# Finishing the last head group by query tile, with its own banks and copies, and adding both biases with one-row float32 matmuls

## The chip, the cores and the metric

The kernel runs on the eight cores of one Trainium2 chip. The sixteen sequences of the batch are split over the cores, two to each; the cores don't exchange anything. The metric is the device time of the slowest core in microseconds. Engine names are those of the profile: PE is TensorE, DVE VectorE, ACT ScalarE, POOL GpSimd, SP SyncE.

## The reference

For each of 16 sequences of 256 tokens with 128 features:

```python
xn = layernorm(x)
qkv = xn @ w_qkv.T + b_qkv             # 16 heads of 8 features; rope on q and k
scores = (q @ k.T) / sqrt(8)           # causal mask, softmax along the keys
o = (ex / (ex.sum(-1) + 1e-8)) @ v     # heads side by side: 128 features
s = o @ w_out.T + b_out
h = relu(xn @ Wq1.T + b1)              # Wq: weights quantised to -1, 0, 1
g = silu(h @ Wq2.T + b2)
out = x + s * g
```

All is float32. The change touches the two bias additions (b2 and b_out) and the last part of attention, projection and gate.

## The kernel before

A core has two sequences (b = 0, 1) of two token tiles of 128 (i = 0, 1), four token tiles in all. The sixteen heads of a sequence are taken in two groups of eight, so there are four head groups, n = 2b + m. A group has six units of work: for each parity jp of the heads, two units (kinds 0 and 1) with two heads each, keys in tile 0 and all 256 queries, and one unit (kind 2) with four heads, keys in tile 1 and queries in tile 1. That gives 24 units. A unit goes through these steps:

- `first_pass` (L343) on PE computes scores with queries on partitions and adds the causal mask with one bf16 matmul (`mask_bf` against `ident_bf`, L366). `maximum` (L699) on DVE takes the row maxima out of it.
- After a group's maxima, `shift` splits them, PE transposes them, and ACT or DVE places them beside q (`place_shift`).
- `second_pass` (L388) on PE computes the scores again with keys on partitions, maximum already taken off. `exponential` (L872) on ACT writes `probs`. `causal` (L1017) on POOL zeroes the entries above the diagonal by an affine select.
- `weigh` (L420) on PE multiplies with the values in 128x32 column tiles, four heads at once, and sums into the bank `pv[:, m]`. One extra column of the values holds ones, so the softmax sum comes with it.

For a whole group: `weighted_copy` (L742 on DVE, L878 on ACT) copies the sums to `oT`, `heads_to_tokens` (L455) transposes them into `tail`, `normalise_heads` (L751) divides by the sum, and for a sequence `heads_to_features` (L467) transposes back into `tail`, a copy to `onT` adds the value bias, `out_project` (L473) multiplies with w_out, and `gate` (L762) on DVE multiplies with the silu gate `gate2` and adds x. SP stores the result of each sequence with one DMA of 128 KB (L297).

All engines run programs written out in order by hand; semaphores set the waits. The main loop (L553) issues first_pass of unit `step` and second_pass of unit `step - 8`, and places the other work at set steps. The feed-forward matmuls (`feed_forward`, L507) stand in steps 16 to 19, one token tile each, and begin in step 16 with the b2 bias for all four tiles in the bank `tail`. Behind the loop PE has a list (L596 to L618) of the last units and the finish of both sequences, with `keep_warm` matmuls of 512 columns in the gaps, whose results nobody reads.

The biases b2 and b_out reach PE as follows: POOL splits the loaded row into three bf16 parts on three partitions of an otherwise zero tile (`split_biases`, L969, nine instructions ahead of the first `causal`), and PE adds them with a 128-row bf16 matmul of ones (L478, L515).

In the last group, `weigh_last` (L442) waits unit by unit for the selects of units 21, 22 and 23 and finishes the sums of all 256 queries in `pv`. The five steps behind it (copy, transposes, normalising, transposes, copy, projection, gate) each take both query tiles at once, and all of them use the bank `tail`.

## Time and profile before

| | us |
|---|---|
| Three timed runs, median (lowest to highest) | 65.33 (65.32 to 65.44) |
| Profiled execution, its own time | 64.72 |
| Its span, slowest core (all: 61.8 to 63.0) | 63.0 |
| PE busy | 51.7 (82%) |
| DVE busy | 38.4 (61%) |
| ACT busy | 39.2 (62%) |
| POOL busy | 36.6 (58%) |

The span is the time from the first to the last instruction of a core; the device time holds some 1.7 us more. A busy PE is not PE at its peak: a matmul's record holds its pass through the array, so the records of neighbours overlap, and what one matmul costs a row of them is the distance from its start to the next one's start. The mean granted TensorE clock of the cores was 0.98 to 1.00 of full speed. The shares of the chain of waits that ended last are PE 48%, ACT 24%, DVE 19%.

### The profile page before, as it was taken

To read this page: it belongs to the slowest core of one execution; us is meant where nothing else is said; L and a number is where in the kernel's file an instruction comes from. 1 tells how busy PE (TensorE), PEld (TensorE's weight loads), DVE (VectorE), ACT (ScalarE), POOL (GpSimd) and SP (SyncE) were. 2 spreads that over 40 slices of the span, in tenths; PEclk is the share of its full clock that TensorE was granted. 3 is DMA by queue.
4 is the path that set the end of the run, shared out by engine and by line. 5 is a ranking of instruction groups with operands and counts; after the bars stand their busy time and mean duration, and the time that the engine had idled before them with its cause. 6 is when DMAs were issued, how large, how long until landed. Compare 5 with 4: busy or idle time off the path is not lost.

```text
span 63.0 us, 1224 instructions; the slowest of 8 cores (61.8 to 63.0 us)
## 1 busy us (share of the span) xinstructions
PE 51.7 (82%) x444; PEld 30.0 (48%) x444; DVE 38.4 (61%) x88; ACT 39.2 (62%) x70; POOL 36.6 (58%) x75
## 2 busy tenths in 40 slices
PE   1999997879999984397879999999598597998600
PEld 0322674555574342285435685775463354644300
DVE  3766279697975677064699467457897213474340
ACT  0812768764245999999879673499996867500000
POOL 5847479906696349898999997011744636600000
PEclk9999999999999999999999999999999999999995
DMA  0782754900770000000059000000000000011002
GB/s 0 178 113 74 241 168 107 215 12 0 155 178 10 0 5 0 0 0 5 5 122 208 3 0 10 0 0 0 0 10 0 0 0 0 0 53 30 0 0 83
DMA packets 2396, 3.13 MB, mean 50 GB/s; under 512 B 317, under 2 KB 1494, under 8 KB 2390
## 3 DMA queue, kind: packets, MB, share of 16 engines
q1 hardware_dynamic: 2354, 3.02, 20.6%
q8 instruction: 3, 0.05, 0.3%
q10 hardware_dynamic: 36, 0.03, 0.3%
q14 instruction: 3, 0.02, 0.1%
HBM read 1.74 MB, written 0.26 MB: 32 GB/s over the span
## 4 chain that ended last, share of the span: by engine, by line
PE 48%; ACT 24%; DVE 19%; issue 3%; DVEq 0%; ACTq 0%
PE misc L309 8%; ACT placed L827 6%; PE pv L437 6%; ACT probs L875 5%; PE scores_q L365 5%; ACT hT_hi L852 4%; ACT hT L853 4%; PE scores_q L366 4%; PE scores_k L416 4%; DVE mneg L709 3%; DVE turned_lo L664 2%; PE scores_k L309 2%; PE tail L464 2%; DVE wabs L676 2%; PE scores_q L329 2%
## 5 line engine op out<-in xcount | busy, mean ns | idle before, releaser
L709 DVE TENSOR_REDUCE mneg<-scores_q 128x2 f32<-128x512 f32 (+1 forms) x24 | 16.3, 688 | 9.8 <-PE scores_q L366 9.8
L1024 POOL TENSOR_SCALAR_AFFINE_SELECT probs<-probs 128x256 f32<-128x256 f32 (+1 forms) x24 | 11.8, 503 | 9.5 <-ACT probs L875 9.2
L875 ACT ACTIVATE probs<-scores_k 128x512 f32<-128x512 f32 x22 | 12.6, 600 | 4.3 <-PE scores_k L416 4.0
L416 PE MATMUL scores_k<-placed 128*128 128x256 f16 (+1 forms) x58 | 8.5, 248 | 2.0 <-ACT placed L827 1.9
L309 PE MATMUL misc<-warm 128*128 128x512 bf16 x21 | 8.5, 506 | 1.3 <-DVE warm L622 1.3
L366 PE MATMUL scores_q<-mask_bf,ident_bf 128*128 128x256 bf16 (+1 forms) x24 | 7.5, 312 | 0.0
L827 ACT COPY placed<-misc 32x1024 f16<-32x1024 f16 x7 | 7.0, 1003 | 0.2
L416 PEld LDWEIGHTS scores_k<-placed 128*128 128x128 f16 x58 | 4.5, 98 | 4.6 <-ACT placed L827 2.4
L437 PE MATMUL pv<-probs,vaug 128*32 128x256 f32 (+1 forms) x112 | 6.0, 332 | 0.0
L365 PE MATMUL scores_q<-qk_stack,placed 128*128 128x256 f16 (+1 forms) x40 | 5.7, 246 | 0.0
L1015 POOL TENSOR_TENSOR hT_lo<-hT,hT_hi 128x512 f16<-128x512 f32 x4 | 4.6, 1156 | 0.0
L943 POOL MEMSET placed<- 128x512 f32 x8 | 3.8, 525 | 1.2 <-DVE xn L641 1.2
L309 PEld LDWEIGHTS misc<-warm 128*128 128x128 bf16 x21 | 2.4, 122 | 3.9 <-issue 2.6
L437 PEld LDWEIGHTS pv<-probs,vaug 128*32 128x32 f32 x112 | 2.9, 109 | 2.6 <-issue 0.6
L365 PEld LDWEIGHTS scores_q<-qk_stack,placed 128*128 128x128 f16 x40 | 3.2, 98 | 1.1 <-issue 0.3
L365 PE MATMUL scores_q<-qk_stack 32*128 32x256 f16 (+1 forms) x24 | 3.5, 245 | 0.2 <-ACT qk_stack L844 0.2
L1000 POOL TENSOR_TENSOR turn_a<-qk_biased,tables 128x256 f32<-128x256 f32 x2 | 1.8, 920 | 2.7 <-ACT qk_biased L866 2.7
L366 PEld LDWEIGHTS scores_q<-mask_bf,ident_bf 128*128 128x128 bf16 x24 | 2.3, 97 | 1.7 <-issue 1.3
L866 ACT ACTIVATE qk_biased<-pv,pack 128x256 f32<-128x256 f32 x4 | 1.7, 474 | 2.0 <-PE pv L329 2.0
L464 PE MATMUL tail<-ident,oT 128*128 128x128 f32 x8 | 1.7, 297 | 1.3 <-ACT oT L881 0.6
L1009 POOL TENSOR_TENSOR turned_lo<-turned,turned_hi 128x256 f16<-128x256 f32 x2 | 1.3, 670 | 2.3 <-ACT turned_hi L836 2.3
L309 PE MATMUL scores_k<-warm 128*128 128x512 bf16 x7 | 2.7, 379 | 0.0
(138 smaller groups left out, 104.9 us busy)
## 6 DMA issues: line engine op xcount, KB each, us to landing
placed<-qk_stack SPq DMA_DIRECT2D x8, 128.0 KB, 2.4
pack<-pack_in SPq DMA_DIRECT2D x1, 512.0 KB, 4.2
placed<-pattern_in SPq DMA_DIRECT2D x4, 128.0 KB, 2.6
pack<-pack_in SPq DMA_DIRECT2D x1, 258.0 KB, 3.9
xs<-x SPq DMA_DIRECT2D x2, 128.0 KB, 3.1
y<-res SPq DMA_DIRECT2D x2, 128.0 KB, 1.9
pack<-pack_in SPq DMA_DIRECT2D x1, 131.0 KB, 4.1
rope_rows<-rope_in ACTq DMA_DIRECT2D x1, 30.0 KB
```

The lines of the kernel that those rows point to most:

```text
L309: nc.tensor.matmul(bank, warm[:, 0:bank.shape[0]], warm[:, :], start=True, stop=True)
L365: nc.tensor.matmul(blocks[:, i, keys], q[:, g, queries], k[:, g, keys], start=i == 0, stop=False)
L366: nc.tensor.matmul(blocks[:, :, queries], ident_bf[:, :], mask_bf[:, :].unsqueeze(1).broadcast_to([P, heads, P]), start=False, stop=True). ...
L416: mm = nc.tensor.matmul(keys_bank(unit)[:, wide * i:wide * (i + 1)], k[:, g, keys], q[:, g, queries], start=True, stop=True)
L437: mm = nc.tensor.matmul(bank[QUAD * g:QUAD * (g + 1), P * tile:S], values_of(T * b + tile, h, jp), p, start=tile == 0 and jp == 0, stop=ti ...
L464: mm = nc.tensor.transpose(tail[:, P * i:P * (i + 1)], oT[:, n, P * i:P * (i + 1)], ident)
L709: nc.vector.tensor_reduce(dst, src, axis=AX_X, op=ALU.max, negate=True).then_inc(max_ready, 1)
L827: nc.scalar.copy(placed[other:other + QUAD, b, jp, m, :, :], misc[own:own + QUAD, :].bitcast(F16)[:, 0:S].unsqueeze(1).broadcast_to([QUAD, ...
L875: nc.scalar.activation(probs[:, n, u // 3, KINDS[u % 3], :], keys_bank(unit), ACT.Exp, scale=SCALE).then_inc(exp_ready, 1)
L943: pool.memset(placed[:, b, jp, m, :, :].rearrange("p g s -> p (g s)").bitcast(F32), 0.0).then_inc(placed_cleared, 1)
L1015: pool.tensor_tensor(hT_lo[:, f, :], hT[:, f, :], hT_hi[:, f, :], ALU.subtract).then_inc(h_lo_ready, 1)
L1024: nc.gpsimd.affine_select(out=view, in_=view, pattern=[[0, heads], [1, P]], compare_op=ALU.is_ge, fill=0.0, base=0, channel_multiplier=-1) ...
```

## The change

- **Biases.** `split_biases` and its tiles go. Both biases are added with a matmul whose operands are one row each: `ones[0:1, :]` and the loaded `bias_rows`, in float32.
- **Masks.** Units 22 and 23 get the causal mask by PE: a bf16 mask matmul is added to `second_pass`, and POOL's select goes for these two.
- **Order on PE behind the loop.** second_pass(23) and weigh(3, 0) come ahead of heads_to_features(0), which now writes `misc`, and heads_to_tokens(2) waits for `onorm_ready` instead of the gate. `weigh_last` becomes `add_last_sums(3)` and `(4)`, key tile 0 alone. Key tile 1 of the last four heads (unit 23) is added later, by `add_last_unit`, straight into the token layout of query tile 1 (`pv[:, 0]`), on top of the transposed sums that `last_heads_to_tokens` writes there.
- **Banks.** `open_last_projection` writes b_out into two half banks of `scores_q`, one per query tile; `out_project(0)` uses `scores_k`; the last transposes use `misc` and `pv[:, 1]`.
- **By query tile.** normalise, transpose, copy, projection and gate of the last sequence run once per query tile with 128 columns. Batch 0's copy to `onT` moves from ACT to DVE; the two copies of the last sequence move from DVE to ACT. DVE's order becomes: normalise_heads(1), weighted_copy(2), features_copy(0), normalise_heads(2), weighted_copy(3), normalise_last(0), gate(0), normalise_last(1), last_gate(0), last_gate(1).
- **Stores.** Sequence 1 is stored in two halves of 64 KB, the first by SP, the second by ACT.
- **Warm matmuls.** In the tail two remain, of five.

The diff without the declarations and without most of the body of `split_biases`:

```diff
 MASKED = -1e30
 KINDS = (0, 1, 2)
 LAG = 8
+MASKED_BY_PE = 22
 PACKS = 3
 WEIGHTS, LATE = 1, 2
 VALUES_STEP = 2
@@ -103,11 +104,6 @@
...
@@ -294,10 +287,11 @@
             place_stacks(0)
             place_stacks(1)
             results = out.rearrange("b (i p) d -> b p i d", p=P)
-            for b in range(NB):
-                sp.wait_ge(res_ready, b + 1)
-                sp.dma_start(results[b], res[:, b, :].rearrange("p (i d) -> p i d", i=T)).then_inc(stored, 16)
-            sp.wait_ge(stored, 16 * NB)
+            sp.wait_ge(res_ready, 1)
+            sp.dma_start(results[0], res[:, 0, :].rearrange("p (i d) -> p i d", i=T)).then_inc(stored, 16)
+            sp.wait_ge(res_ready, 2)
+            sp.dma_start(results[1][:, 0, :], res[:, 1, 0:P]).then_inc(stored, 16)
+            sp.wait_ge(stored, 32)
 
         @block.tensor
         def _(pe):
@@ -411,10 +405,14 @@
                 wide = 512 // heads
                 keys = slice(0, P) if kind < 2 else slice(P, S)
                 queries = slice(S - wide, S)
+                masked = unit >= MASKED_BY_PE
                 for i in range(heads):
                     g = 2 * kind + i if kind < 2 else i
                     mm = nc.tensor.matmul(keys_bank(unit)[:, wide * i:wide * (i + 1)], k[:, g, keys], q[:, g, queries],
-                                          start=True, stop=True)
+                                          start=i == 0 or not masked, stop=not masked)
+                if masked:
+                    mm = nc.tensor.matmul(keys_bank(unit).rearrange("p (h q) -> p h q", h=heads)[:, :, 0:P], mask_bf[:, :],
+                                          ident_bf[:, :].unsqueeze(1).broadcast_to([P, heads, P]), start=False, stop=True)
                 mm.then_inc(second_ps, 1)
 
             def weigh(n, jp):
@@ -439,18 +437,38 @@
                 if jp == 1:
                     mm.then_inc(pv_ps, 1)
 
-            def weigh_last(n):
-
-                b, m = n // 2, n % 2
-                bank = pv[:, m, 0:S]
-                for step, (tile, places) in enumerate(((0, range(0, 2)), (0, range(2, 4)), (1, range(G)))):
-                    pe.wait_ge(causal_ready, NU * n + 4 + step)
-                    for g in places:
-                        p = probs[:, n, 1, g // 2, S * (g % 2):S * (g % 2 + 1)] if tile == 0 else probs[:, n, 1, 2, P * g:P * (g + 1)]
-                        mm = nc.tensor.matmul(bank[QUAD * g:QUAD * (g + 1), P * tile:S],
-                                              values_of(T * b + tile, head_of(2 * m + 1, g), 1), p,
-                                              start=False, stop=tile == 1)
-                mm.then_inc(pv_ps, 1)
+            def add_last_sums(u):
+
+                n, b, unit = NG - 1, NB - 1, NU * (NG - 1) + u
+                if unit < MASKED_BY_PE:
+                    pe.wait_ge(causal_ready, unit + 1)
+                else:
+                    pe.wait_ge(exp_ready, unit + 1)
+                for i in range(2):
+                    mm = nc.tensor.matmul(pv[QUAD * (2 * (u - 3) + i):QUAD * (2 * (u - 3) + i + 1), 1, 0:S],
+                                          values_of(T * b, head_of(3, 2 * (u - 3) + i), 1),
+                                          probs[:, n, 1, u - 3, S * i:S * (i + 1)], start=False, stop=True)
+                if u == 4:
+                    mm.then_inc(pv_ps, 1)
+
+            def last_heads_to_tokens():
+
+                pe.wait_ge(oT_ready, NG)
+                pe.wait_ge(onorm_ready, NG - 1)
+                for i in range(T):
+                    mm = nc.tensor.matmul((tail[:, 0:P], pv[:, 0, 0:P])[i], oT[:, NG - 1, P * i:P * (i + 1)], ident,
+                                          start=True, stop=i == 0)
+                    if i == 0:
+                        mm.then_inc(o_ps, 1)
+
+            def add_last_unit():
+
+                pe.wait_ge(exp_ready, LAST)
+                for g in range(G):
+                    mm = nc.tensor.matmul(pv[:, 0, SLOT * (2 * g + 1):SLOT * (2 * g + 2)],
+                                          probs[:, NG - 1, 1, 2, P * g:P * (g + 1)],
+                                          vaug[:, NT - 1, 2 * head_of(3, g) + 1, :], start=False, stop=g == G - 1)
+                mm.then_inc(o_ps, 1)
 
             def heads_to_tokens(n):
                 pe.wait_ge(oT_ready, n + 1)
@@ -459,7 +477,7 @@
                 if n % 2 == 1:
                     pe.wait_ge(onorm_ready, n)
                 elif n >= 2:
-                    pe.wait_ge(sg_ready, n // 2)
+                    pe.wait_ge(onorm_ready, n)
                 for i in range(T):
                     mm = nc.tensor.transpose(tail[:, P * i:P * (i + 1)], oT[:, n, P * i:P * (i + 1)], ident)
                 mm.then_inc(o_ps, 1)
@@ -467,20 +485,37 @@
             def heads_to_features(b):
                 pe.wait_ge(onorm_ready, 2 * (b + 1))
                 for i in range(T):
-                    mm = nc.tensor.transpose(tail[:, P * i:P * (i + 1)], onorm[:, b, i, :], ident)
+                    mm = nc.tensor.transpose(misc[:, P * i:P * (i + 1)], onorm[:, b, i, :], ident)
                 mm.then_inc(onT_ps, 1)
 
             def out_project(b):
 
-                if b == 0:
-                    pe.wait_ge(pack_loaded[LATE], 16)
-                pe.wait_ge(onT_ready, b + 1)
-                nc.tensor.matmul(tail[:, 0:S], ones_bf[:, :], bias_parts[:, 1:2, :].broadcast_to([P, T, D]),
+                pe.wait_ge(exp_ready, LAST - 1)
+                pe.wait_ge(onT_ready, 1)
+                bank = second_bank[:, 0, :]
+                nc.tensor.matmul(bank[:, 0:S], ones[0:1, :], bias_rows[:, D:2 * D].unsqueeze(1).broadcast_to([1, T, D]),
                                  start=True, stop=False)
                 for i in range(T):
-                    mm = nc.tensor.matmul(tail[:, P * i:P * (i + 1)], onT[:, b, P * i:P * (i + 1)], wout,
+                    mm = nc.tensor.matmul(bank[:, P * i:P * (i + 1)], onT[:, b, P * i:P * (i + 1)], wout,
                                           start=False, stop=i == T - 1)
                 mm.then_inc(proj_ps, 1)
+
+            def open_last_projection():
+
+                pe.wait_ge(exp_ready, LAST - 2)
+                for i in range(T):
+                    nc.tensor.matmul(first_bank[:, i, 0:P], ones[0:1, :], bias_rows[:, D:2 * D], start=True, stop=False)
+
+            def last_to_features(i):
+
+                pe.wait_ge(onorm_ready, NG + i)
+                nc.tensor.transpose((misc[:, 0:P], pv[:, 1, 0:P])[i], onorm[:, 1, i, :], ident).then_inc(onT_ps, 1)
+
+            def last_projection(i):
+
+                pe.wait_ge(onT_ready, 2 + i)
+                nc.tensor.matmul(first_bank[:, i, 0:P], onT[:, 1, P * i:P * (i + 1)], wout, start=False, stop=True
+                                 ).then_inc(proj_ps, 1)
 
             def values():
 
@@ -510,9 +545,8 @@
                     pe.wait_ge(h_lo_ready, FB)
                     pe.wait_ge(weights_ready, 2)
                     pe.wait_ge(v_ready, 1)
-                    pe.wait_ge(ones_bf_made, 1)
-                    pe.wait_ge(bias_ready, 3)
-                    nc.tensor.matmul(tail[:, :], ones_bf[:, :], bias_parts[:, 0:1, :].broadcast_to([P, NT, D]),
+                    pe.wait_ge(bias_loaded, 16)
+                    nc.tensor.matmul(tail[:, :], ones[0:1, :], bias_rows[:, 0:D].unsqueeze(1).broadcast_to([1, NT, D]),
                                      start=True, stop=False)
                 for f in range(FB):
                     for k, part in enumerate((hT_hi, hT_lo)):
@@ -604,18 +638,22 @@
             second_pass(21)
             weigh(2, 1)
             second_pass(22)
+            second_pass(23)
+            weigh(3, 0)
             heads_to_features(0)
-            second_pass(23)
+            heads_to_tokens(2)
+            add_last_sums(3)
+            add_last_sums(4)
+            open_last_projection()
             out_project(0)
-            weigh(3, 0)
-            heads_to_tokens(2)
-            weigh_last(3)
-            keep_warm(2)
-            heads_to_tokens(3)
-            keep_warm(2)
-            heads_to_features(1)
-            keep_warm(1)
-            out_project(1)
+            last_heads_to_tokens()
+            add_last_unit()
+            keep_warm(1, second_bank[:, 1, :])
+            last_to_features(0)
+            keep_warm(1, second_bank[:, 1, :])
+            last_to_features(1)
+            last_projection(0)
+            last_projection(1)
 
         @block.vector
         def _(dve):
@@ -746,7 +784,7 @@
 
             def features_copy(b):
                 dve.wait_ge(onT_ps, b + 1)
-                dve.tensor_scalar(onT[:, b, :], tail[:, 0:S], bv, None, ALU.add).then_inc(onT_ready, 1)
+                dve.tensor_scalar(onT[:, b, :], misc[:, 0:S], bv, None, ALU.add).then_inc(onT_ready, 1)
 
             def normalise_heads(n):
                 dve.wait_ge(o_ps, n + 1)
@@ -764,7 +802,7 @@
                 dve.wait_ge(proj_ps, b + 1)
                 if b == 0:
                     dve.wait_ge(gate_ready, 1)
-                nc.vector.scalar_tensor_tensor(sg[:, b, :], tail[:, 0:S], 0.5, gate2[:, S * b:S * (b + 1)],
+                nc.vector.scalar_tensor_tensor(sg[:, b, :], second_bank[:, 0, 0:S], 0.5, gate2[:, S * b:S * (b + 1)],
                                                ALU.mult, ALU.mult).then_inc(sg_ready, 1)
                 dve.wait_ge(sg_ready, b + 1)
                 dve.tensor_tensor(res[:, b, :], sg[:, b, :], xs[:, T * b:T * (b + 1), :].rearrange("p i d -> p (i d)"),
@@ -791,16 +829,37 @@
                     nc.vector.scalar_tensor_tensor(gate2[:, :], th[:, :], 1.0, tail[:, :], ALU.add, ALU.mult
                                                    ).then_inc(gate_ready, 1)
 
+            def normalise_last(i):
+
+                heads = (tail[:, 0:P], pv[:, 0, 0:P])[i].rearrange("p (n w) -> p n w", w=SLOT)
+                inverse = linv[:, NG - 1, 8 * i:8 * (i + 1)]
+                dve.wait_ge(o_ps, NG + i)
+                nc.vector.reciprocal(inverse, heads[:, :, DK]).then_inc(inverse_ready, 1)
+                dve.wait_ge(inverse_ready, NG + i)
+                dve.tensor_tensor(onorm[:, 1, i, D // 2:D].rearrange("p (h d) -> p h d", d=DK), heads[:, :, 0:DK],
+                                  inverse.unsqueeze(2).broadcast_to([P, 8, DK]), ALU.mult).then_inc(onorm_ready, 1)
+
+            def last_gate(i):
+
+                tokens = slice(P * i, P * (i + 1))
+                dve.wait_ge(proj_ps, 2 + i)
+                nc.vector.scalar_tensor_tensor(sg[:, 1, tokens], first_bank[:, i, 0:P], 0.5,
+                                               gate2[:, S + P * i:S + P * (i + 1)], ALU.mult, ALU.mult).then_inc(sg_ready, 1)
+                dve.wait_ge(sg_ready, 2 + i)
+                dve.tensor_tensor(res[:, 1, tokens], sg[:, 1, tokens], xs[:, T + i, :], ALU.add).then_inc(res_ready, 1)
+
             shift_last(1)
             place_shift(3, 1)
             normalise_heads(1)
             weighted_copy(2)
-            gate(0)
+            features_copy(0)
             normalise_heads(2)
             weighted_copy(3)
-            normalise_heads(3)
-            features_copy(1)
-            gate(1)
+            normalise_last(0)
+            gate(0)
+            normalise_last(1)
+            last_gate(0)
+            last_gate(1)
 
         @block.scalar
         def _(act):
@@ -879,10 +938,6 @@
 
                 act.wait_ge(pv_ps, n + 1)
                 nc.scalar.activation(oT[:, n, :], pv[:, n % 2, 0:S], ACT.Identity, bias=sum_eps).then_inc(oT_ready, 1)
-
-            def features_copy(b):
-                act.wait_ge(onT_ps, b + 1)
-                nc.scalar.activation(onT[:, b, :], tail[:, 0:S], ACT.Identity, bias=bv).then_inc(onT_ready, 1)
 
             for step in range(1, LAST):
                 if HIDDEN_STEP <= step < HIDDEN_STEP + FB:
@@ -915,11 +970,15 @@
             exponential(16)
             exponential(17)
             weighted_copy(1)
-            for unit in range(18, 22):
+            for unit in range(18, LAST):
                 exponential(unit)
-            features_copy(0)
-            exponential(22)
-            exponential(23)
+            for i in range(T):
+                act.wait_ge(onT_ps, 2 + i)
+                nc.scalar.activation(onT[:, 1, P * i:P * (i + 1)], (misc[:, 0:P], pv[:, 1, 0:P])[i], ACT.Identity, bias=bv
+                                     ).then_inc(onT_ready, 1)
+            act.wait_ge(res_ready, 3)
+            act.dma_start(out.rearrange("b (i p) d -> b p i d", p=P)[1][:, 1, :], res[:, 1, P:S]).then_inc(late_stored, 16)
+            act.wait_ge(late_stored, 16)
 
         @block.gpsimd
         def _(pool):
@@ -966,26 +1025,6 @@
                 pool.wait_ge(vaug_made, NT)
                 pool.memset(vaug[:, :, 1:2 * H + 1:2, DK:DK + 1], 1.0).then_inc(vaug_made, 1)
 
-            def split_biases():
-
-                pool.memset(ones_bf[:, :], 1.0).then_inc(ones_bf_made, 1)
-                pool.memset(bias_parts[:, :, :].rearrange("p w d -> p (w d)"), 0.0).then_inc(bias_cleared, 1)
-                pool.wait_ge(bias_loaded, 16)
-                pool.wait_ge(bias_cleared, 1)
-                part = [bias_parts[QUAD * k:QUAD * k + 1, :, :].rearrange("p w d -> p (w d)") for k in range(3)]
...
             def low_x(b):
                 pool.wait_ge(xnT_ready, b + 1)
                 pool.wait_ge(xnT_hi_ready, b + 1)
@@ -1032,8 +1071,7 @@
             low(0)
             low(1)
             clear_placed(1)
-            split_biases()
-            for unit in range(LAST):
+            for unit in range(MASKED_BY_PE):
                 causal(unit)
                 if 1 <= unit < 1 + FB:
                     low_h(unit - 1)
```

## Rows read from the trace of the kernel before

**Rows 1.** the chain of waits in order of time, core 0: start, length, what.

```profile
36.84 0.28 PE tail L515
...
40.14 0.60 ACT probs L875
```

**Rows 2.** stretches, core 0: length, PE, PEld, DVE, ACT, POOL busy; granted clock.

```profile
36.00:40.00 4.00, 4.00 (x55) 2.86 (x53) 2.60 (x6) 1.75 (x3) 2.98 (x6) 1.00 0.02 4
...
56.00:60.00 4.00, 3.03 (x26) 1.29 (x14) 1.84 (x6) 0.00 (x0) 0.00 (x0) 1.00 0.11 33
```

**Rows 3.** PE in order of time, 13.5 to 18.8 us: start, length, instruction.

```profile
14.82 0.38 PE L309 MATMUL scores_k<-warm 128*128 128x512 bf16 x1
15.13 0.39 PE L365 MATMUL scores_q<-qk_stack 32*128 32x256 f16 x2
15.45 0.28 PE L366 MATMUL scores_q<-mask_bf,ident_bf 128*128 128x256 bf16 x1
...
15.78 1.03 PE L329 MATMUL pv<-xnT,pack 128*128 128x256 f32 x4
16.74 0.39 PE L365 MATMUL scores_q<-qk_stack 32*128 32x128 f16 x4
```

**Rows 4.** PE in order of time around the feed-forward's first matmul.

```profile
36.73 0.39 PE L515 MATMUL tail<-bias_parts,ones_bf 128*128 128x512 bf16 x1
36.95 0.22 PE L519 MATMUL tail<-w2q,hT_hi 128*128 128x128 f16 x1
```

**Rows 5.** PE in order of time, the tail.

```profile
52.31 0.39 PE L416 MATMUL scores_k<-placed 128*128 128x256 f16 x2
52.54 0.38 PE L470 MATMUL tail<-ident,onorm 128*128 128x128 f32 x2
52.76 0.39 PE L416 MATMUL scores_k<-placed 128*128 128x128 f16 x4
...
53.69 0.61 PE L481 MATMUL tail<-pack,onT 128*128 128x128 f32 x4
54.23 0.86 PE L437 MATMUL pv<-probs,vaug 128*32 128x256 f32 x16
55.02 0.44 PE L464 MATMUL tail<-ident,oT 128*128 128x128 f32 x2
55.38 0.86 PE L450 MATMUL pv<-probs,vaug 128*32 128x256 f32 x16
```

**Rows 6.** DVE in order of time, the tail.

```profile
52.45 0.48 DVE L745 TENSOR_SCALAR oT<-pv,pack 128x256 f32<-128x256 f32 x1 [1.79 <-PE pv L437]
...
57.33 0.26 DVE L754 RECIPROCAL linv<-tail 128x16 f32<-128x16 f32 x1 [0.53 <-PE tail L464]
57.62 0.29 DVE L757 TENSOR_TENSOR onorm<-tail,linv 128x128 f32<-128x128 f32 x1
...
59.75 0.42 DVE L767 SCALAR_TENSOR_TENSOR sg<-tail,gate 128x256 f32<-128x256 f32 x1 [0.82 <-PE tail L481]
60.21 0.42 DVE L770 TENSOR_TENSOR res<-sg,xs 128x256 f32<-128x256 f32 x1
```

**Rows 7.** ACT in order of time, the tail.

```profile
51.41 1.09 ACT L875 ACTIVATE probs<-scores_q 128x512 f32<-128x512 f32 x2 [0.52 <-PE scores_q L416]
52.96 0.47 ACT L885 ACTIVATE onT<-tail,pack 128x256 f32<-128x256 f32 x1 [0.46 <-PE tail L470]
```

**Rows 8.** POOL in order of time: split_biases, the last low_h, late selects.

```profile
29.18 0.39 POOL L986 CAST bias_parts<-bias_second 1x256 bf16<-1x256 f32 x1
...
35.52 1.15 POOL L1015 TENSOR_TENSOR hT_lo<-hT,hT_hi 128x512 f16<-128x512 f32 x1
...
52.08 1.00 POOL L1024 TENSOR_SCALAR_AFFINE_SELECT probs<-probs 128x512 f32<-128x512 f32 x2 [0.71 <-ACT probs L875]
```

**Rows 9.** the last store: its issue on SP, and the landing of both stores.

```profile
60.66 0.40 SPq L299 DMA_DIRECT2D y<-res  x1
...
DMA to landing us min/median/max: 1.9/1.9/2.0
```

More of the change, by code:

```diff
@@ L105, in attention_ffn_gate @@
         place = sb("place", [P, P], F16)
-        ones_bf = sb("ones_bf", [P, P], BF16)
-        bias_parts = sb("bias_parts", [P, 2, D], BF16)
-        bias_first = sb("bias_first", [1, 2 * D])
-        bias_second = sb("bias_second", [1, 2 * D])
-        bias_middle = sb("bias_middle", [1, 2 * D], BF16)
         warm = sb("warm", [P, 512], BF16)
@@ L173, in attention_ffn_gate @@
         stored = sem("stored")
+        late_stored = sem("late_stored")
         warm_made = sem("warm_made")
@@ L187, in attention_ffn_gate @@
         place_made = sem("place_made")
-        ones_bf_made = sem("ones_bf_made")
-        bias_cleared = sem("bias_cleared")
-        bias_split = sem("bias_split")
-        bias_ready = sem("bias_ready")
         ident_made = sem("ident_made")
@@ L967, in clear_vaug @@
                 pool.memset(vaug[:, :, 1:2 * H + 1:2, DK:DK + 1], 1.0).then_inc(vaug_made, 1)
-            def split_biases():
-                pool.memset(ones_bf[:, :], 1.0).then_inc(ones_bf_made, 1)
-                pool.memset(bias_parts[:, :, :].rearrange("p w d -> p (w d)"), 0.0).then_inc(bias_cleared, 1)
-                pool.wait_ge(bias_loaded, 16)
-                pool.wait_ge(bias_cleared, 1)
-                part = [bias_parts[QUAD * k:QUAD * k + 1, :, :].rearrange("p w d -> p (w d)") for k in range(3)]
-                pool.tensor_copy(part[0], bias_rows[:, :]).then_inc(bias_ready, 1)
-                pool.wait_ge(bias_ready, 1)
-                pool.tensor_tensor(bias_first[:, :], bias_rows[:, :], part[0], ALU.subtract).then_inc(bias_split, 1)
-                pool.wait_ge(bias_split, 1)
-                pool.tensor_copy(bias_middle[:, :], bias_first[:, :]).then_inc(bias_split, 1)
-                pool.wait_ge(bias_split, 2)
-                pool.tensor_copy(part[1], bias_middle[:, :]).then_inc(bias_ready, 1)
-                pool.wait_ge(bias_ready, 2)
-                pool.tensor_tensor(bias_second[:, :], bias_first[:, :], bias_middle[:, :], ALU.subtract).then_inc(bias_split, 1)
-                pool.wait_ge(bias_split, 3)
-                pool.tensor_copy(part[2], bias_second[:, :]).then_inc(bias_ready, 1)
-                pool.wait_ge(bias_ready, 3)
             def low_x(b):
```

## The prediction

> **What bounds the kernel now.** I read the chain of waits first. For some five microseconds before 40.1 us it runs on PE, through the b2 bias matmul of the feed-forward (L515) [rows 1], and the stretches say the same: PE is busy 4.00 of 4.00 us from 36 to 40, at full granted clock [rows 2]. Whatever PE does more in step 16 is therefore paid in full: ACT's exponential at 40.14 waits for PE [rows 1], and the chain then runs over ACT, DVE and PE without a pause to the end. Next I read PE, DVE and ACT in order of time for the last ten microseconds, because the change rewrites that part. From 52.31 PE alternates with one other engine: score passes, bias and projection of batch 0, sums, and then the ladder of batch 1 (copy, transposes, reciprocal, product, transposes, copy, projection, gate), each step 256 columns wide [rows 5 to 7]. The last result is written at 60.63, its store is issued at 60.66 and lands 1.9 us later [rows 6, 9]; the span ends at 63.0. The profiled execution took 64.72 us, 0.61 under the median of 65.33; I work out a difference on its trace and add it to the median.
>
> **Step 16: the b2 bias.** Before: one bf16 matmul over 512 columns, started at 36.73, the next at 36.95: 0.22 us of PE [rows 4]. After: one-row float32 over 512 columns. No one-row float32 matmul stands in the trace. The nearest row in type is the q/k projection: four records (two matmuls of 256 float32 columns) from 15.78 to 16.74, 0.96 us, with the step into the 32-row matmul behind them [rows 3]; without that step of about 0.1 it is 0.86 for 512 columns, two records per matmul. The nearest row in shape is the 32-row pass: its two matmuls of 256 columns take 0.32 (15.13 to 15.45), the same pair on 128 rows 0.23 (52.31 to 52.54), and the 512-column warm matmul ahead of it takes 0.31 (14.82 to 15.13) where 512 columns take 0.22 [rows 3 to 5]. So going into a short-row tile and coming back costs 0.09 each. Bounds for the new matmul: 0.22 (a one-row operand is as cheap as bf16) and 0.86 + 0.18 = 1.04. I take 1.04, since it is float32 and nothing in the rows makes fewer rows stream faster. Loss: 1.04 - 0.22 = 0.82, bounds 0 and 0.82, all on the path.
>
> The Trainium skill, TensorEngine Tiling (Array Packing), section Key Properties, states that changing the tiling mode, not just the tile, drains TensorE. The trace agrees with its 0.09 per change. Without any drain the loss of this step would be 0.64 and the forecast below some 0.4 lower.
>
> **POOL.** split_biases goes: its last copy ends at 29.57 [rows 8], and the causal selects stand behind it. Without it the selects can follow their exponentials at once, but the last consumer is low_h(3), done at 36.67, just as PE comes to L515 after its own unbroken row of work [rows 1, 8]. PE gains nothing before 36.7, and later POOL is idle between selects. Value 0, bounds -0.2 (less sharing beside DVE's maxima) and 0.
>
> **The tail, on the axis of before (the 0.82 is added at the end).** PE in order, by its starts [rows 5]:
> - second_pass(22) at 52.31: 0.22 and a 256-column mask 0.11, to 52.64. second_pass(23): 0.22 and a 512-column mask 0.22, to 53.08. The exponentials of 20 and 21 end at 52.50 [rows 7]; 22 can start at 52.83 instead of 53.3 and 23 ends about 53.9. The masks cost PE 0.33 and take two selects off the way; the copy of onT leaves ACT's queue.
> - weigh(3,0): select 20 and 21 end at 53.08 [rows 8], so no wait. Into column tiles 0.09 (the four records at 53.69 are worth 0.45, the next start is 0.54 later), then 0.79: 53.96. Before it started at 54.23, so here 1.06 is gained.
> - heads_to_features(0): 0.22 (52.54 to 52.76): 54.18. heads_to_tokens(2): 0.36 (55.02 to 55.38): 54.54. It no longer waits for the gate.
> - add_last_sums, first key tile: of the 0.79 of a whole weigh the second tile is a third of 0.64 streamed: 0.58, to 55.12, results at 55.15. Exponential 22 is long done.
> - open_last_projection: two float32 matmuls of 128 columns, 0.45 (the pair of L481 at 53.69, and 256 float32 columns of [rows 3] are 0.43): 55.57. out_project(0): one-row float32 over 256 columns 0.43, out of the short tile 0.10, projection 0.45: 56.55.
>
> Meanwhile DVE: features_copy(0) from 54.4 to 54.8 (a 256-column copy is 0.48 [rows 6]), normalise_heads(2) to 55.35, weighted_copy(3) to 55.86. Its oT is ready 0.7 before PE asks for it at 56.55: in the new order PE, not the copy, is late. That is where the one-row float32 matmuls hurt a second time: 0.45 + 0.43 + 0.10 against 0.11 for a bf16 bias.
>
> From there the ladder by query tile. Half-width prices, worked out from the 256-column ones by taking half of the part that grows with the columns: reciprocal 0.25 (0.26), product 0.23 (0.29), gate product 0.29 (0.42), addition 0.29 (0.42) [rows 6], ACT's copy 0.36 (0.47) [rows 7].
> - Token transpose of tile 0: 0.22 and some 0.16 to the result: 56.93. DVE reciprocal and product, with 0.03 between: 57.46.
> - add_last_unit: eight float32 records at 0.11: PE is done at 57.85, result 58.0.
> - gate(0) on DVE stands ahead of normalise_last(1): 0.42 + 0.03 + 0.42: 58.35. So tile 1, ready at 58.0, waits 0.35. normalise_last(1): 58.87.
> - Transpose 59.19, ACT's copy 59.57, last_projection(1) 0.44: 60.01. last_gate(0) holds DVE to 60.06. last_gate(1): 0.29 + 0.04 + 0.29: 60.70.
>
> Before: 60.63. The tail alone: +0.07. What was gained by weighing early (1.06) is spent on the masks, two opened banks, float32 biases and the queueing of two gates. Bounds: -0.7 (below) and +0.4.
>
> **The stores.** Half of batch 1 goes out early from SP, the other half, 64 KB, from ACT's queue. The issue takes 0.40 and the landing 1.9 [rows 9] for twice the bytes; I take -0.10, bounds -0.3 and +0.1. The Trainium skill, DMA: Bandwidth & Descriptors, on the roughly 2 us fixed cost, puts most of it in the write receipt, and not in bytes; the trace's 1.9 us for 128 KB is in keeping with it. By that rule this term would be 0 and the forecast 0.1 higher.
>
> **Sum.** +0.82 + 0.07 - 0.10 = +0.79: 65.5 on the profiled execution's scale, 65.33 + 0.79 = 66.1 against the median.
>
> **Rivals.**
> *One-row float32 is as cheap as bf16 (the other side).* Streaming, not rows, sets the time in every row I have, but none has one row in float32. If it went at the bf16 price, step 16 would lose nothing; open_last_projection would cost 0.11 and the bias 0.11, with no change of tile, and PE would reach last_heads_to_tokens at 55.79, 0.76 earlier, just when oT is ready. The same ladder ends at 59.94, so -0.69 - 0.10 = -0.79: 64.5. It decides for faster when 512 one-row columns cost less than about 0.5: both step 16 and the tail hold 512 of them, so the total is 2 x (price - 0.22) + 0.28 for the changes of tile - 0.79. For it: nothing but the lack of a row. Against it: [rows 3].
> *Cover.* The loss in step 16 is partly absorbed, for instance because POOL's earlier selects take waits out between 40 and 50 us, and the tail saves 0.2 by shorter turns between DVE and PE. Then +0.2: 65.5. For it: the chain in that stretch passes through short operations beside POOL. Against it: PE at 4.00 of 4.00 [rows 2].
> *The clock.* PE idles 0.8 us before the last transpose, with one warm matmul per gap where two stand now. Should the granted clock fall to 1.2 GHz, PE's remaining pieces (transpose 0.32, projection 0.44) grow by about half: +0.4: 66.5. Against it: the stretch from 56 to 60, where PE is busy 3.03 of 4.00, still has it at 1.00 [rows 2].
>
> **How the numbers follow.** My forecast 0.60; cheap one-row 0.12; cover 0.15; clock 0.13. A difference of 0.2%, 0.13 us, is about what a measurement can tell. Faster: the cheap one-row case and a little of cover, 0.13. Same: over half of cover's lower part, 0.10. Slower: 0.77. The range of 8 in 10: from 65.3 (cover's lower end, the tail at its better bound) to 66.6 (clock).
>
> **What would show it.** The b2 bias: two records, and the next start about 1.0 us later; if 0.2, the first rival. The stretch around it slides back by about 0.8 and stays so up to second_pass(22). In the tail: exponential 22 and 23 following at once; DVE idle before normalise_last(0), waiting for PE; normalise_last(1) right behind gate(0); the last result about 8.4 us after second_pass(22) starts. If last_heads_to_tokens waits for oT rather than for PE, my account of the tail is wrong; if the slide is absorbed by 45 us, that of step 16.

## The result and the profile after

The changed kernel is slower: 65.46 us median (65.00 to 66.11, 20 runs) against 64.83 (64.10 to 65.51, 20 runs), ratio 1.0131, 95% interval 1.0098 to 1.0164. At 64.83 that is +0.85 us, 0.64 to 1.06; the difference of the two medians is 0.63. The forecast was +0.79. The profiled execution took 65.32 us with a span of 63.6, against 64.72 and 63.0: +0.60.

Medians in this document hold all executions, while a ratio leaves out those more than 1.5% above the kernel's fastest, here eight of the kernel before (65.24 us and more) but only two of the changed one (66.02 and 66.11). So this ratio is too large. The twelve quickest executions of each kernel average 64.68 us before and 65.35 after, a difference of 0.67, and this is the figure to hold against the traces; the last section shows why twelve.

PE in order of time, core 6 of the changed kernel (start, length, instruction). The first two rows answer [rows 4], the others [rows 5]:

```profile
36.67 1.12 PE L549 MATMUL tail<-bias_rows,ones 1*128 1x512 f32 x2
37.72 0.23 PE L553 MATMUL tail<-w2q,hT_hi 128*128 128x128 f16 x1
...
53.10 0.39 PE L411 MATMUL scores_k<-placed 128*128 128x256 f16 x2
...
53.97 0.86 PE L435 MATMUL pv<-probs,vaug 128*32 128x256 f32 x16
...
55.34 0.64 PE L448 MATMUL pv<-probs,vaug 128*32 128x256 f32 x8
55.91 0.71 PE L507 MATMUL scores_q<-bias_rows,ones 1*128 1x128 f32 x4
56.46 0.59 PE L496 MATMUL scores_k<-bias_rows,ones 1*128 1x256 f32 x2
56.98 0.71 PE L499 MATMUL scores_k<-pack,onT 128*128 128x128 f32 x4
57.53 0.39 PE L459 MATMUL tail<-ident,oT 128*128 128x128 f32 x2
...
57.98 0.96 PE L468 MATMUL pv<-vaug,probs 128*128 128x16 f32 x8
58.79 0.38 PE L303 MATMUL scores_k<-warm 128*128 128x512 bf16 x1
```

The b2 bias now holds PE from 36.67 to 37.72, 1.05 us, two records instead of one. It starts where it did before (36.73 on the core of [rows 4]), and second_pass(22) starts at 53.10 instead of 52.31. From the bias to second_pass(22) it is 16.43 us, before 15.58. I call these 0.85 us the slide.

DVE in order of time in the same tail, to be held against [rows 6]:

```profile
56.12 0.47 DVE L783 TENSOR_SCALAR oT<-pv,pack 128x256 f32<-128x256 f32 x1
57.95 0.21 DVE L837 RECIPROCAL linv<-tail 128x8 f32<-128x8 f32 x1 [1.36 <-PE tail L459]
58.20 0.22 DVE L839 TENSOR_TENSOR onorm<-tail,linv 128x64 f32<-128x64 f32 x1
58.34 0.41 DVE L805 SCALAR_TENSOR_TENSOR sg<-scores_k,gate 128x256 f32<-128x256 f32 x1
...
59.13 0.20 DVE L837 RECIPROCAL linv<-pv 128x8 f32<-128x8 f32 x1
...
60.96 0.29 DVE L846 SCALAR_TENSOR_TENSOR sg<-scores_q,gate 128x128 f32<-128x128 f32 x1
61.28 0.29 DVE L849 TENSOR_TENSOR res<-sg,xs 128x128 f32<-128x128 f32 x1
```

The copy of the last sums, weighted_copy(3), ends at 56.59 and then DVE is idle for 1.36 us, waiting for PE's transposes at L459. PE is the one that is late, with the opened banks (L507, L496) in its row. The last result is done at 61.57. From the start of second_pass(22) to there it is 8.47 us; before, from 52.31 to 60.63, 8.32. I call this the tail below. It is the same to 0.02 us on all eight cores of each kernel, and so is the distance from the bias to second_pass(22). Both tell variants apart better than the device times, which spread over 1 us and more.

The last stores of the changed kernel: the issue on ACT in order of time, and the time to landing of each store (the last row answers [rows 9]):

```profile
61.61 0.38 ACTq L980 DMA_DIRECT2D y<-res  x1
```

```profile
y<-res SPq DMA_DIRECT2D x1, 128.0 KB, 1.9
y<-res SPq DMA_DIRECT2D x1, 64.0 KB, 1.6
y<-res ACTq DMA_DIRECT2D x1, 64.0 KB, 1.6
```

Half the bytes land in 1.6 us instead of 1.9, and from the last result to the end of the span it is 2.0 us (61.57 to 63.6) instead of 2.4 (60.63 to 63.0).

The account of the traces: +0.85 between the bias and second_pass(22), +0.15 in the tail, -0.34 behind it, together +0.66. This agrees with the 0.67 between the twelve quickest of each, and lies at the lower end of the interval of the ratio. (The profiled spans differ by 0.60 and not 0.66 because the bias starts 0.06 earlier on core 6.)

### The profile page after: what moved, and what is told of

Same layout as the page of the kernel before. It is cut to its first block, busy times and chain, and to the rows that moved or that the text cites. A ratio compares the mean times of both kernels' runs of the same rounds, so it can differ in the third digit from the quotient of the medians.

```text
span 63.6 us, 1231 instructions; the slowest of 8 cores (62.6 to 63.6 us)
## 1 busy us (share of the span) xinstructions
PE 52.7 (83%) x450; PEld 31.4 (49%) x450; DVE 38.5 (60%) x92; ACT 39.4 (62%) x71; POOL 32.3 (51%) x65
## 4 chain that ended last, share of the span: by engine, by line
PE 41%; ACT 24%; DVE 18%; DMA 8%; issue 3%; SPq 1%; DVEq 0%; ACTq 0%
DMA pack<-pack_in 8%; ACT placed L886 6%; PE pv L435 6%; ACT probs L934 5%; PE scores_q L359 5%; ACT hT_hi L911 4%; PE scores_k L411 4%; ACT hT L912 4%; PE scores_q L360 4%; DVE mneg L747 3%; PE scores_k L303 2%; DVE turned L696 2%; DVE wabs L714 2%; PE scores_q L323 2%; PE tail L553 2%
## 5 line engine op out<-in xcount | busy, mean ns | idle before, releaser
L1063 POOL TENSOR_SCALAR_AFFINE_SELECT probs<-probs 128x256 f32<-128x256 f32 (+1 forms) x22 | 10.9, 503 | 13.1 <-ACT probs L934 12.8
L303 PE MATMUL misc<-warm 128*128 128x512 bf16 x16 | 6.0, 482 | 1.3 <-DVE warm L660 1.3
L303 PEld LDWEIGHTS misc<-warm 128*128 128x128 bf16 x16 | 1.8, 120 | 3.3 <-issue 2.1
L303 PE MATMUL scores_k<-warm 128*128 128x512 bf16 x9 | 3.4, 378 | 0.0
L323 PE MATMUL scores_q<-xnT,pack 128*128 128x256 f32 x8 | 2.0, 388 | 0.8 <-DMA pack<-pack_in 0.8
```

Of the source, the lines that this page charges most:

```text
L303: nc.tensor.matmul(bank, warm[:, 0:bank.shape[0]], warm[:, :], start=True, stop=True)
L323: mm = nc.tensor.matmul(qk_bank(b, side)[:, S * swapped:S * (swapped + 1)], wqk[:, 2 * side + swapped, :], xnT[:, b, :], start=True, stop= ...
L1063: nc.gpsimd.affine_select(out=view, in_=view, pattern=[[0, heads], [1, P]], compare_op=ALU.is_ge, fill=0.0, base=0, channel_multiplier=-1) ...
```

## Experiments

Every ratio is to the kernel before on the same chip, with its 95% interval. For each run the three stretches of its trace (bias to second_pass(22), tail, and what is behind it) add up to a difference that lies in the interval of its ratio.

**One edit to the kernel before: a float32 one-row bias in step 16.**

```diff
-                    pe.wait_ge(ones_bf_made, 1)
-                    pe.wait_ge(bias_ready, 3)
-                    nc.tensor.matmul(tail[:, :], ones_bf[:, :], bias_parts[:, 0:1, :].broadcast_to([P, NT, D]),
+                    pe.wait_ge(bias_loaded, 16)
+                    nc.tensor.matmul(tail[:, :], ones[0:1, :], bias_rows[:, 0:D].unsqueeze(1).broadcast_to([1, NT, D]),
```

> The kernel before with one edit: the b2 bias of step 16 comes from a one-row float32 matmul; everything else, the POOL splitting included, stays. Theory A (my prediction: PE has no slack in step 16, the matmul costs 1.05 instead of 0.22): the start of second_pass(22) moves from 52.3 to 53.1, and the kernel takes 0.8 us more than before, ratio 1.012. Theory B (part of the slide in the changed kernel comes from elsewhere, such as POOL's new timing, or it is absorbed without the new tail): at most +0.3 us, ratio under 1.005.

Measured: ratio 1.0144 (1.0086 to 1.0203), 65.63 against 64.77. PE in order of time, core 1:

```profile
36.73 1.12 PE L514 MATMUL tail<-bias_rows,ones 1*128 1x512 f32 x2
...
53.16 0.39 PE L416 MATMUL scores_k<-placed 128*128 128x256 f16 x2
```

The bias starts at 36.73 as before, and second_pass(22) 16.43 us later, to the hundredth the distance of the changed kernel. So the whole slide ahead of the tail is this one matmul, and POOL's new timing (its splitting is still in this run) neither adds nor gives anything. The matmul alone makes the kernel at least as slow as the whole change does. Theory A holds, B falls.

**The changed kernel with b2 back in bf16.** split_biases is put back, and the b2 matmul reads its parts; the edit above in reverse.

> The changed kernel with the b2 bias back to the bf16 matmul of split parts (POOL splits again); the float32 one-row bias of the projections, the new order and the split stores stay. Theory A: the slide of 0.8 before the tail is gone, the tail costs +0.15 and the last store gives back 0.35: 0.2 us under before, ratio 0.997 (0.993 to 1.001). Theory C (the new order itself is what is slow, and step 16 counts for little): still 0.5 us over before, ratio 1.008.

Measured: ratio 1.0006 (0.9967 to 1.0044). The slide is gone: on all eight cores second_pass(22) starts 15.58 or 15.59 us behind the bias, as before, and the tail is the 8.47 of the changed kernel (8.46 to 8.48). The device time is where it was before. The traces' account would be -0.19 (tail +0.15, stores -0.34), 0.997, which the interval holds; it holds no change as well.

**All biases in bf16: the new order alone.**

```diff
-                nc.tensor.matmul(bank[:, 0:S], ones[0:1, :], bias_rows[:, D:2 * D].unsqueeze(1).broadcast_to([1, T, D]),
+                nc.tensor.matmul(bank[:, 0:S], ones_bf[:, :], bias_parts[:, 1:2, :].broadcast_to([P, T, D]),
...
-                    nc.tensor.matmul(first_bank[:, i, 0:P], ones[0:1, :], bias_rows[:, D:2 * D], start=True, stop=False)
+                    nc.tensor.matmul(first_bank[:, i, 0:P], ones_bf[:, :], bias_parts[:, 1, :], start=True, stop=False)
```

> The changed kernel with all biases from bf16 matmuls of split parts: the order and banks of the change alone. Theory A: in the tail two opened banks fall from 0.55 to 0.11 us and the bias of batch 0 from 0.5 to 0.11, so PE reaches last_heads_to_tokens about 0.9 earlier, where the copy oT is just ready, and the last result comes about 0.8 us earlier than in the run with only b2 in bf16: ratio to before 0.985 (0.981 to 0.990). Theory C (the DVE order, two gates in a row and the copies, sets the end): within 0.2 us of the run with b2 alone, ratio 0.995 or more.

Measured: ratio 0.9869 (0.9804 to 0.9933), 63.75 against 64.77. PE in order of time, core 3, and then DVE:

```profile
52.29 0.39 PE L420 MATMUL scores_k<-placed 128*128 128x256 f16 x2
...
55.11 0.28 PE L516 MATMUL scores_q<-bias_parts,ones_bf 128*128 128x128 bf16 x2
55.23 0.27 PE L505 MATMUL scores_k<-bias_parts,ones_bf 128*128 128x256 bf16 x1
55.34 0.61 PE L508 MATMUL scores_k<-pack,onT 128*128 128x128 f32 x4
55.85 0.49 PE L468 MATMUL tail<-ident,oT 128*128 128x128 f32 x2
```

```profile
55.32 0.47 DVE L793 TENSOR_SCALAR oT<-pv,pack 128x256 f32<-128x256 f32 x1
56.37 0.21 DVE L847 RECIPROCAL linv<-tail 128x8 f32<-128x8 f32 x1 [0.58 <-PE tail L468]
...
57.54 0.20 DVE L847 RECIPROCAL linv<-pv 128x8 f32<-128x8 f32 x1
...
59.69 0.29 DVE L859 TENSOR_TENSOR res<-sg,xs 128x128 f32<-128x128 f32 x1
```

The two opened banks cost 0.12 instead of 0.55 and the bias of batch 0 0.11 instead of 0.52. PE is free for the transposes (L468) at 55.85, just behind the copy, which ends at 55.79: here the first rival's picture of the tail has come true, by bf16 rather than by cheap float32. The last result is done at 59.98, the tail is 7.69 us, 0.63 shorter than before and 0.78 shorter than in the changed kernel. The new order with its stores is good for nearly one microsecond (0.63 + 0.34). The one-row float32 matmuls cost more than that: 0.85 ahead of the tail and 0.78 in it. Theory C falls. Which part of the order gives the 0.63 (PE's list, the split by query tile, the copies moved between DVE and ACT, the fewer warm matmuls) was not taken apart, but for the steps varied below.

**The first gate cut in two.** On top of the run before, on DVE:

```diff
+            gate_product(0)
             normalise_last(0)
-            gate(0)
+            gate_add(0)
             normalise_last(1)
```

> The changed kernel with all biases in bf16 and, on DVE, gate(0) cut in two: its product runs ahead of normalise_last(0), in the time in which DVE waits for the transposes, its addition behind it. Theory A: normalise_last(1) no longer waits for a whole gate; the last result comes 0.4 us earlier than with the gate whole: ratio to before 0.979 (0.974 to 0.984). Theory D (the wait is only moved: PE's last unit, done no earlier, then sets it): 0.1 us or less gained, ratio as in the run before this one.

Measured: ratio 0.9886 (0.9825 to 0.9948), not to be told from 0.9869. DVE in order of time, core 2, where second_pass(22) starts at 52.30:

```profile
55.99 0.42 DVE L815 SCALAR_TENSOR_TENSOR sg<-scores_k,gate 128x256 f32<-128x256 f32 x1 [0.20 <-PE scores_k L508]
56.38 0.21 DVE L850 RECIPROCAL linv<-tail 128x8 f32<-128x8 f32 x1
...
57.40 0.21 DVE L850 RECIPROCAL linv<-pv 128x8 f32<-128x8 f32 x1 [0.22 <-PE pv L477]
...
59.56 0.29 DVE L862 TENSOR_TENSOR res<-sg,xs 128x128 f32<-128x128 f32 x1
```

The product runs in the gap ahead of normalise_last(0) and delays nothing. But the reciprocal of tile 1 starts at 57.40 instead of 57.54: it now waits 0.22 for PE's last unit. The tail is 7.55, a gain of 0.14, not of 0.4. Theory D, nearly in full.

**The b2 bias in float32 on 128 rows.** The changed kernel, with

```diff
-                    nc.tensor.matmul(tail[:, :], ones[0:1, :], bias_rows[:, 0:D].unsqueeze(1).broadcast_to([1, NT, D]),
+                    nc.tensor.matmul(tail[:, :], ones[:, :], bias_full[:, :].unsqueeze(1).broadcast_to([P, NT, D]),
```

where POOL clears `bias_full` and copies the row into its first partition.

> The changed kernel with the b2 bias still in float32 but on 128 rows: a zeroed tile with the bias in row 0 against a full tile of ones. Same columns, same type, no short-row tile. Theory E (streaming of float32 sets the price, and the change of tile adds 0.09 each way): the matmul takes 0.86 to 0.88 us to the next start instead of 1.05, and the tail starts 0.18 earlier than in the changed kernel. Theory F (the short row has nothing to do with it, all of the 1.05 is float32): 1.05 again. Theory G (one row was cheaper to stream and the change of tile dearer): over 1.1.

Measured: ratio 1.0053 (1.0009 to 1.0098). PE in order of time, core 2:

```profile
37.09 1.08 PE L552 MATMUL tail<-bias_full,ones 128*128 128x512 f32 x2
38.01 0.22 PE L556 MATMUL tail<-w2q,hT_hi 128*128 128x128 f16 x1
```

From start to start 0.92 us, against 1.05 on one row and 0.22 in bf16. So float32 costs 0.70 of the 0.83, and the short row 0.13: theory E in kind, with the change of tile at 0.13 for both ways and not 0.18, and float32 at 0.92 and not 0.86. The tail is the 8.47 of the changed kernel, and second_pass(22) starts 16.28 us behind the bias, 0.15 less than in the changed kernel. By the trace this makes +0.70 + 0.15 - 0.34 = +0.51 against the kernel before, a ratio of 1.008, which the interval holds.

**One store for sequence 1.** The changed kernel, with the two halves as one DMA of 128 KB on SP behind the last result, and ACT's store gone.

```diff
-            sp.wait_ge(res_ready, 2)
-            sp.dma_start(results[1][:, 0, :], res[:, 1, 0:P]).then_inc(stored, 16)
+            sp.wait_ge(res_ready, 3)
+            sp.dma_start(results[1], res[:, 1, :].rearrange("p (i d) -> p i d", i=T)).then_inc(stored, 16)
```

> The changed kernel with sequence 1 stored by one DMA of 128 KB from SP, behind the last result. Theory H (the halves are what shortens the end: 1.6 us to landing instead of 1.9, and an end on ACT that is no later than one on SP): from the last result to the end of the span 2.3 instead of 2.0, the kernel 0.3 us slower than the changed one, ratio to before 1.017. Theory I (the halves gain nothing, the span ends by something else): as the changed kernel, ratio 1.013, and 2.0 again.

Measured: ratio 1.0149 (1.0104 to 1.0193), which alone can't be told from 1.0131. In order of time, SP of core 4:

```profile
61.63 0.40 SPq L293 DMA_DIRECT2D y<-res  x1
```

Its last result is done at 61.61 and the span ends at 63.9: 2.3 us, against 2.0 with the halves and 2.4 before. The landing is 1.9 again. Theory H by the trace, at about 0.3 us; the device times are too coarse to confirm it. The queue is not the reason: in the changed kernel SP's half landed in 1.6 us as ACT's did. A half has half the bytes and also half the rows of 512 bytes; the runs do not tell these two apart.

**The last unit ahead of the transposes.** All biases in bf16; PE adds unit 23 into a bank that a matmul of zeros has opened, then come the transposes of both query tiles and the projection of batch 0. On DVE:

```diff
             normalise_last(0)
-            gate(0)
             normalise_last(1)
+            gate(0)
```

and on PE:

```diff
-            out_project(0)
-            last_heads_to_tokens()
             add_last_unit()
-            keep_warm(1, second_bank[:, 1, :])
+            last_heads_to_tokens()
+            out_project(0)
             last_to_features(0)
```

> All biases in bf16, and the last unit is added ahead of the transposes of the last sums, in the time in which PE has the copy oT to wait for; projection of batch 0 behind them; on DVE both normalise_last ahead of gate(0). If the wait of the last DVE steps for add_last_unit (0.81 us of PE between two dependent steps) is what kept the split gate from gaining more than 0.14: the last result comes 7.1 to 7.3 us after the start of second_pass(22) (7.69 with all biases in bf16 alone, 7.55 with the gate split), ratio to before about 0.980. If DVE's own work sets the end (two normalisings, a gate of 256 and two of 128 columns in a row), 7.5 or more and a ratio of 0.986.

Measured: ratio 0.9774 (0.9720 to 0.9827), 63.64 against 64.83. In the profiled execution the clock of core 5 fell for a while at mid-kernel (last section), so its span is not used; the tail is the same on all its cores. PE and then DVE, core 5:

```profile
52.98 0.39 PE L420 MATMUL scores_k<-placed 128*128 128x256 f16 x2
...
55.98 1.02 PE L478 MATMUL pv<-vaug,probs 128*128 128x16 f32 x8
56.84 0.47 PE L468 MATMUL tail<-ident,oT 128*128 128x128 f32 x2
...
57.48 0.61 PE L508 MATMUL scores_k<-pack,onT 128*128 128x128 f32 x4
57.93 0.27 PE L521 MATMUL misc<-ident,onorm 128*128 128x128 f32 x1
```

```profile
57.35 0.21 DVE L846 RECIPROCAL linv<-tail 128x8 f32<-128x8 f32 x1 [0.86 <-PE tail L468]
...
58.13 0.42 DVE L814 SCALAR_TENSOR_TENSOR sg<-scores_k,gate 128x256 f32<-128x256 f32 x1
...
60.04 0.29 DVE L858 TENSOR_TENSOR res<-sg,xs 128x128 f32<-128x128 f32 x1
```

The last result is done at 60.33, the tail is 7.35. That is between the two expectations, 0.34 under the run with all biases in bf16. Both normalisings now follow each other. What is left is DVE: it is nearly without a gap from 57.35 on, and its wait has moved to the front, where the transposes start at 56.84, since the last unit takes longer than the copy that it was to fill.

**The same with the masks of units 22 and 23 on POOL.**

```diff
-MASKED_BY_PE = 22
+MASKED_BY_PE = 24
...
-                pe.wait_ge(exp_ready, LAST)
+                pe.wait_ge(causal_ready, LAST)
```

> As the run before, with the masks of units 22 and 23 back on POOL as affine selects and the two mask matmuls gone from PE. If the masks on PE cost their 0.33 on the path, as my working says, everything behind them starts 0.33 earlier and the last result comes 0.3 earlier, ratio 0.975. If the selects come late for add_last_sums (the exponential of 22, then 0.41 us of POOL) or for add_last_unit (0.64), the gain is eaten: the sums wait for POOL, and the time is the same as with PE's masks or longer.

Measured: ratio 0.9749 (0.9701 to 0.9797), 63.17 against 64.83. PE, POOL and DVE in order of time, core 5:

```profile
52.18 0.61 PE L420 MATMUL scores_k<-placed 128*128 128x256 f16 x6
52.73 0.86 PE L444 MATMUL pv<-probs,vaug 128*32 128x256 f32 x16
...
54.10 0.64 PE L457 MATMUL pv<-probs,vaug 128*32 128x256 f32 x8
...
54.85 1.02 PE L478 MATMUL pv<-vaug,probs 128*128 128x16 f32 x8
```

```profile
53.28 1.12 POOL L1092 TENSOR_SCALAR_AFFINE_SELECT probs<-probs 128x256 f32<-128x256 f32 x2 [0.34 <-ACT probs L943]
```

```profile
58.91 0.29 DVE L858 TENSOR_TENSOR res<-sg,xs 128x128 f32<-128x128 f32 x1
```

weigh(3,0) starts 0.55 behind second_pass(22) instead of 0.87. The selects end at 54.40, and the last unit starts at 54.85: they are in time. The tail is 7.02 (52.18 to 59.20), 0.33 shorter: PE's masks cost what they hold PE for. The intervals of the two ratios overlap; that this is the better of the two rests on the trace.

This version is faster than both kernels of the case: 1.30 us under before in the tail, and 0.34 behind it, together 1.64; measured, 2.5% or 1.6 us.

## The prediction, point by point

- **PE has no slack in step 16, and the one-row float32 matmul costs 1.04.** Right: 1.05, and the edit alone moves the tail by 0.85. Its parts were shared out a little wrong: 0.92 for float32 and 0.13 for the short row, where I had 0.86 and 0.18. The Trainium skill's rule that a change of tiling mode drains TensorE (TensorEngine Tiling (Array Packing), Key Properties) agrees with these rows in sign: the one-row matmul takes 0.13 us more than the one on 128 rows.
- **POOL's splitting gives nothing.** Right: 16.43 us from the bias to second_pass(22) with it and without it.
- **PE's order up to add_last_sums.** Right to 0.01: moved by the 0.79 by which second_pass(22) starts later here (53.10 and 52.31), I had weigh(3,0) at 53.96, add_last_sums at 55.33 and open_last_projection at 55.91; measured 53.97, 55.34 and 55.91.
- **PE's price for the opened banks, bias and projection.** Mis-sized: 0.45, 0.53 and 0.45, measured 0.55, 0.52 and 0.55. last_heads_to_tokens starts at 57.53 instead of 57.34. What I had too small is the change of tile, not the matmuls. In both places here the first float32 record behind such a change is longer, and its weights begin to load only when it starts, where behind a bf16 bias on 128 rows they load 0.11 ahead. The first of the four records of L507, behind the column tiles of L448, took 0.372 us and the others 0.270; I had counted nothing there. The first record of the projection (L499), behind the one-row bias, took 0.377 and the others 0.275; my 0.10 for this change is already in the bias's 0.52, so here too 0.10 was missing. So the four records last 0.71 in the changed kernel and 0.61 in [rows 5]. Where no short tile stands beside them they hold PE for 0.45 (57.48 to 57.93 in the run with the last unit first), so my reading of [rows 5] was right.
- **PE late, not the copy.** Right: DVE idle for 1.36 behind it.
- **The ladder.** The halves were worth about what I worked out (reciprocal 0.21, product 0.22, gate 0.29 and 0.29, ACT's copy 0.37, against 0.25, 0.23, 0.29, 0.29, 0.36).
- **gate(0) delays normalise_last(1) by 0.35.** Mis-sized: gate(0) ended where I had it (tile 1's reciprocal at 59.13, forecast 59.14), but PE's last unit started 0.2 later than in my working (57.98). So less of the delay was the gate's, and only 0.14 was to be had by cutting it.
- **The tail.** +0.07 forecast, +0.15 measured. The errors in it partly cancel, which is luck: ACT's last copy ends at 60.38 where I had 60.36, although last_heads_to_tokens was 0.19 late. The 0.08 that is left arises behind it: the last gate starts at 60.96, forecast 60.87.
- **The stores.** Mis-sized: -0.10 forecast, -0.34 in the trace, a little past the bound of -0.3. Landing fell from 1.9 to 1.6 us with half the bytes. I had held against it only the fixed cost of the Trainium skill (DMA: Bandwidth & Descriptors, Anatomy of one DMA), which would have made the term 0. That was half of the rule: the same section, for transfers that GpSimd issues, adds bytes / 436e9 s, which for 64 KB less is an estimated 0.15 us. The trace has 0.3, and it decides. The run with one store puts 0.3 of the 0.34 on the split.
- **Sum.** +0.79 forecast, +0.66 by the traces, +0.67 between the twelve quickest of each, +0.85 (0.64 to 1.06) by the ratio. Slide +0.85 for +0.82, tail +0.15 for +0.07, stores -0.34 for -0.10: the mechanism was right, and the largest error is the stores'.
- **The time itself.** 66.1 us forecast, 65.46 measured. Most of this gap is not the change: I added the difference to 65.33, the median of three executions (65.32 to 65.44) that are among the eight longest of the twenty, while the median of the twenty is 64.83. The measured time lies in my range of 65.3 to 66.6, but close to its lower end.
- **Rivals.** Cheap one-row float32: refuted by 1.05. Cover: nothing was absorbed, refuted by the single edit. Clock: in the changed kernel the granted clock stayed at 9 tenths or more in every slice but the last, as before; the tail's steps took their usual times, so none ran at the lower level.

## What to carry to other kernels

A bias that is added by a matmul has to be paid in the engine's time on the path, not in instructions saved elsewhere: float32 over 512 columns held PE for 0.92 to 1.05 us where bf16 took 0.22, while the POOL instructions that it replaced (eight, not nine as written above) were on nobody's path. Where a change has several parts, price each on the engine that the chain runs over; here the order and the stores were worth about one microsecond, and the one-row float32 matmuls cost 1.6. When a wait of one engine is filled with other work, look at what the filled work holds up next: cutting the gate gained 0.14, moving the last unit and both masks 0.67.

## What was unexpected

- A float32 matmul with 16 columns is hardly cheaper than one with 128: add_last_unit's four took 0.81 us (57.98 to 58.79), 0.20 each, and the transposing ones of 128 columns 0.22 each (57.53 to 57.98 for two).
- The clock can fall in the middle of the kernel, on one core alone. Stretches of core 2 of the run with b2 in bf16 (length; PE, PEld, DVE, ACT, POOL busy; granted clock; DMA):

```profile
core 2: us, PE busy (x) PEld busy (x) DVE busy (x) ACT busy (x) POOL busy (x), PEclk, DMA share, GB/s
...
22.00:26.00 4.00, 1.98 (x15) 1.20 (x16) 1.96 (x4) 3.95 (x7) 3.43 (x9) 0.96 0.01 2
26.00:28.00 2.00, 2.00 (x11) 1.45 (x10) 1.09 (x2) 1.79 (x3) 1.79 (x4) 0.50 0.00 0
28.00:30.00 2.00, 2.00 (x17) 1.59 (x16) 0.54 (x1) 1.49 (x3) 1.86 (x5) 0.72 0.02 4
```

  PE was busy 1.98 of 4.00 us from 22 to 26, with one idle piece of 1.89 us in it, and then got 0.50 (the 1.2 GHz level) for the next stretch. Its second_pass(22) starts at 53.01, on the other seven cores between 51.28 and 52.28. These seven run the same program and kept 1.00 from 26 to 28, after as little PE work (1.88 to 2.15 of 4.00). So a core can lose about 0.7 us there or not, which is the size of what this case measures. The same fall, to 0.50 from 26 to 28, stands on core 2 of the run with b2 in float32 on 128 rows and on core 5 of the one with the last unit first. It goes with the spread of the device times: in each of the eight longest executions of the changed kernel (65.82 to 66.11 us) some core had a mean granted clock of 0.967 or 0.968, and in the twelve others (65.00 to 65.58) none was below 0.982. In 34 further executions of the kernel before, the eleven of 65.13 us and more had a core at 0.970 to 0.972, the 23 of 64.96 and less had none below 0.981. That these means come from the same fall is seen only in the three profiled executions. What sets it off on one core and not on another is open. I had looked for such a fall in the tail only, where none came.
- A store of 64 KB landed 0.3 us earlier than one of 128 KB (1.6 and 1.9), a clear part of the whole time at this size.
